# A recommender tower on eight cores: another fold, another last tile, another form of the two last layers

## What was changed

The fold of tiles 0 to 6 becomes three contiguous additions on VectorE in three successive slots (384, 128 and 128 columns), and its relu moves to ScalarE, some slots later. In the last tile the owners of the banks are swapped, so that it ends in a ScalarE bank, which is now the short one (three fields); the last fold is five additions and a maximum with a tile of zeros, on VectorE, in an order that takes the accumulators and the last bank first and GpSimd's total later. The second top layer is turned: h1 is the stationary operand, the 256 outputs are columns, and both h1 and the weights are split in a high and a low fp32r part (12 passes); ScalarE makes the high part of the weights at slot 59 and GpSimd the low part after its additions for tile 5. The bias comes in by a product with a row of ones. The last layer is one instruction on VectorE: relu, times the weights, row sum; the store goes out from 64 partitions. The products that only keep TensorE busy near the end are fp32r over 256 columns, fewer of them.

```diff
-          "SSVVSSSVVS", "SSVVSSSVVS", "SVSVSVSVSV", "SVSVSVSVSV"]
+          "SSVVSSSVVS", "SSVVSSSVVS", "SVSVSVSVSV", "VSVSVSVSVS"]
...
-FOLD_AT = [14, 26, 36, 46, 58, 66, 76]
-SUM_AT = [24, 45, 47, 67, 67, 78]
+FOLD_STEPS = 3
+FOLD_AT = [14, 26, 36, 46, 57, 65, 75]
+RELU_AT = [18, 30, 39, 49, 62, 69, 79]
+SUM_AT = [24, 45, 47, 67, 67, 76]
+TOP_HIGH_AT = 59
+TOP_LOW_AFTER = 5
...
-WARM_LAST, WARM_P2 = 14, 3
+WARM_LAST, WARM_P2 = 6, 2
...
-    short = [owner[t].index("V") if t < LAST else owner[t].rindex("V") for t in range(TILES)]
+    short = [owner[t].index("V") if t < LAST else owner[t].rindex("S") for t in range(TILES)]
...
-            sp.dma_start(out.rearrange("b a -> a b"), y_row[:]).then_inc(out_sent, 16)
+            sp.dma_start(out, y_col[:]).then_inc(out_sent, 16)
...
+                if t == TOP_LOW_AFTER:
+
+                    pool.wait_ge(top_hi_done, 1)
+                    nc.gpsimd.tensor_tensor(wt2_lo[:], wt2[:], wt2_hi[:].bitcast(F32), ALU.subtract
+                                            ).then_inc(top_lo_done, 1)
...
+            def stay_warm(count):
+
+                for _ in range(count):
+                    nc.tensor.matmul(warm_bank, w2_hi[:, 0:P], w2_hi[:, 0:UNIT_COLS],
+                                     start=True, stop=True)
...
-            keep_warm(x1_bank, WARM_LAST)
+            pe.wait_ge(acc_done, accs_by(v_banks - 2))
+            stay_warm(WARM_LAST)
+
+            pe.wait_ge(scaled_done, s_banks)
+            pe.wait_ge(zero_set, 2)
+            nc.tensor.matmul(h2_bank, ones_row[:], bt2[:], start=True, stop=False, skip_group_check=True)
             sum_over_d(LAST)
-
-            pe.wait_ge(scaled_done, s_banks)
-            keep_warm(row_bank, WARM_P2)
+            stay_warm(WARM_P2)
...
-            for half, done in enumerate((h1_act_done, h1_dve_done)):
-                pe.wait_ge(done, 1)
-                for u in range(T2):
-                    for i in range(half * T1 // 2, (half + 1) * T1 // 2):
-                        last = nc.tensor.matmul(h2_bank[u][:, 0:B], wt2[:, i, u * P:(u + 1) * P], h1[:, i, :],
-                                                start=(i == 0), stop=(i == T1 - 1), skip_group_check=True)
...
-            for u in range(T2):
-                last = nc.tensor.matmul(row_bank[0:1, 0:B], wt3[:, u:u + 1], h2[:, u, :],
-                                        start=(u == 0), stop=(u == T2 - 1))
-            last.then_inc(row_full, 1)
+            pe.wait_ge(top_lo_done, 1)
+            for half in range(2):
+
+                pe.wait_ge(h1_hi_done, half + 1)
+                for i in range(half * T1 // 2, (half + 1) * T1 // 2):
+                    nc.tensor.matmul(h2_bank, h1_hi[:, i, :], wt2_hi[:, i, :], start=False, stop=False,
+                                     skip_group_check=True)
+                    nc.tensor.matmul(h2_bank, h1_hi[:, i, :], wt2_lo[:, i, :], start=False, stop=False,
+                                     skip_group_check=True)
+            pe.wait_ge(h1_lo_done, 2)
+            for i in range(T1):
+                last = nc.tensor.matmul(h2_bank, h1_lo[:, i, :], wt2_hi[:, i, :], start=False, stop=(i == T1 - 1),
+                                        skip_group_check=True)
+            last.then_inc(h2_full, 1)
...
+            def relu_x2(t):
+
+                act.wait_ge(fold_step, FOLD_STEPS * (t + 1))
+                after(act, p2_full, t - X2_RING + 1)
+                nc.scalar.activation(x2[t % X2_RING][:], x2_sum[t % 2][:], ACT.Relu).then_inc(x2_done, 1)
...
+                    if slot in RELU_AT:
+                        relu_x2(RELU_AT.index(slot))
+                    if slot == TOP_HIGH_AT:
+
+                        act.wait_ge(top_in, 16 * TOP_DMAS)
+                        nc.scalar.activation(wt2_hi[:], wt2[:], ACT.Copy).then_inc(top_hi_done, 1)
...
-                sum_blocks(x2_sum[t % 2][:], t, blocks).then_inc(fold_step, 1)
-
-                dve.wait_ge(fold_step, 2 * t + 1)
-                after(dve, p2_full, t - X2_RING + 1)
-                nc.vector.tensor_scalar(x2[t % X2_RING][:], x2_sum[t % 2][:], 0.0, None, ALU.max).then_inc(fold_step, 1)
+            def fold(t, step):
+
+                done = FOLD_STEPS * t + step
+                if step == 0:
+                    dve.wait_ge(acc_done, accs_until(t + 1))
+                    dve.wait_ge(pool_step, pool_until(t + 1))
+                    add(folded[t % 2][:], sums[t % 2][:, 0:3, :], sums[t % 2][:, 3:6, :]).then_inc(fold_step, 1)
+                elif step == 1:
+                    dve.wait_ge(fold_step, done)
+                    add(folded[t % 2][:, 0, :], folded[t % 2][:, 0, :], folded[t % 2][:, 1, :]).then_inc(fold_step, 1)
+                else:
+                    dve.wait_ge(fold_step, done)
+                    after(dve, x2_done, t - 1)
+                    add(x2_sum[t % 2][:], folded[t % 2][:, 0, :], folded[t % 2][:, 2, :]).then_inc(fold_step, 1)
+
+            def fold_last():
...
+                dve.wait_ge(acc_done, accs_until(TILES))
+                dve.wait_ge(scaled_done, s_banks)
+                add(one, accs, ends[:, 0:2, :]).then_inc(fold_step, 1)
+                dve.wait_ge(fold_step, done + 1)
+                add(one[:, 0, :], one[:, 0, :], ends[:, 2, :]).then_inc(fold_step, 1)
+                dve.wait_ge(pool_step, pool_until(TILES))
+                add(two, total[:, 0:2, :], total[:, 2:4, :]).then_inc(fold_step, 1)
+                dve.wait_ge(fold_step, done + 3)
+                add(two, one, two).then_inc(fold_step, 1)
+                dve.wait_ge(fold_step, done + 4)
+                add(x2_sum[LAST % 2][:], two[:, 0, :], two[:, 1, :]).then_inc(fold_step, 1)
+                dve.wait_ge(fold_step, done + 5)
...
+                nc.vector.tensor_tensor(x2[LAST % X2_RING][:], x2_sum[LAST % 2][:], zero[:], ALU.max
+                                        ).then_inc(x2_done, 1)
...
+            dve.wait_ge(h2_full, 1)
+            dve.wait_ge(top_in, 16 * TOP_DMAS)
+            nc.vector.scalar_tensor_tensor(out=y_terms[:], in0=h2_bank, scalar=0.0, in1=wt3[:], op0=ALU.max,
+                                           op1=ALU.mult, accum_out=y_col[:]).then_inc(y_done, 1)
```

More of the change, by code:

```diff
@@ L138, in build @@
     N1, N2 = w_top1.shape[1], w_top2.shape[1]
-    T1, T2 = N1 // P, N2 // P
+    T1 = N1 // P
     CTX = ctx_t.shape[0]
@@ L193, in build @@
         wt2 = sb("wt2", [P, T1, N2])
-        wt3 = sb("wt3", [P, T2])
-        bt2 = sb("bt2", [P, T2])
+        wt2_hi = sb("wt2_hi", [P, T1, N2], F32R)
+        wt2_lo = sb("wt2_lo", [P, T1, N2], F32R)
+        wt3 = sb("wt3", [B, N2])
+        bt2 = sb("bt2", [1, N2])
+        ones_row = sb("ones_row", [1, B])
         ctx_sb = sb("ctx_sb", [CTX + 1, B])
@@ L213, in build @@
         sums = [sb(f"sums{i}", [P, LAST_BANKS.stop, S]) for i in range(2)]
+        folded = [sb(f"folded{i}", [P, 3, S]) for i in range(2)]
         x2_sum = [sb(f"x2_sum{i}", [P, S]) for i in range(2)]
+        last_sums = sb("last_sums", [P, 4, S])
+        zero = sb("zero", [P, S])
         x2 = [sb(f"x2_{i}", [P, S]) for i in range(X2_RING)]
@@ L218, in build @@
         p2_t = sb("p2_t", [S, B])
-        h1 = sb("h1", [P, T1, B])
-        h2 = sb("h2", [P, T2, B])
-        y_row = sb("y_row", [1, B])
+        h1_hi = sb("h1_hi", [P, T1, B], F32R)
+        h1_lo = sb("h1_lo", [P, T1, B], F32R)
+        y_terms = sb("y_terms", [B, N2])
+        y_col = sb("y_col", [B, 1])
         y_banks = {o: psum(f"y_banks_{o}", [P, RING[o] * BANK]) for o in "VS"}
@@ L231, in build @@
         h1_bank = [bank[:, 0:T1 // 2 * B] for bank in (turn_bank, y_bank["V"][v_banks % RING["V"]])]
-        h2_bank = [y_bank["S"][0], y_bank["S"][1]]
-        row_bank = y_bank["S"][2]
+        h2_bank = y_bank["S"][0][0:B, 0:N2]
+        warm_bank = y_bank["V"][(v_banks - 2) % RING["V"]][:, 0:UNIT_COLS]
         idx_loaded = sem("idx_loaded")
@@ L270, in build @@
         fold_step = sem("fold_step")
+        x2_done = sem("x2_done")
+        zero_set = sem("zero_set")
+        top_hi_done = sem("top_hi_done")
+        top_lo_done = sem("top_lo_done")
         p2_full = sem("p2_full")
@@ L273, in build @@
         h1_full = sem("h1_full")
-        h1_act_done = sem("h1_act_done")
-        h1_dve_done = sem("h1_dve_done")
+        h1_hi_done = sem("h1_hi_done")
+        h1_lo_done = sem("h1_lo_done")
         h2_full = sem("h2_full")
-        h2_act_done = sem("h2_act_done")
-        h2_dve_done = sem("h2_dve_done")
-        row_full = sem("row_full")
         y_done = sem("y_done")
@@ L346, in _ @@
             sp.dma_start(wt2[:], w_top2.rearrange("(t p) n -> p t n", p=P)).then_inc(top_in, 16)
-            sp.dma_start(wt3[:], w_top3).then_inc(top_in, 16)
+            sp.dma_start(wt3[:], w_top3.rearrange("n a -> a n").broadcast_to([B, N2])).then_inc(top_in, 16)
             sp.dma_start(wt1_ctx[CTX:CTX + 1, :], b_top1.rearrange("(a n) -> a n", a=1)).then_inc(top_in, 16)
```

(77 more changed lines are left out.)

## The computation

```python
e = jnp.stack([tbl_f[ids[:, f]] for f in range(39)], axis=1)          # (512, 39, 16)
def layer(x0, xk, W, b):
    return relu(jnp.einsum('bhd,bmd,shm->bsd', xk, x0, W) + b[None, :, None])
x1 = layer(e, e, W1, b1)                                              # 128 maps
x2 = layer(e, x1, W2, b2)                                             # 128 maps
z = jnp.concatenate([x1.sum(-1), x2.sum(-1)], -1)                     # p1, p2
h = jnp.concatenate([z, dense_ctx], axis=1)                           # 272 columns
h = jnp.maximum(h @ W_top1 + b_top1, 0.0)                             # 512
h = jnp.maximum(h @ W_top2 + b_top2, 0.0)                             # 256
y = h @ W_top3                                                        # 1
```

## The kernel as it stood

| | |
|---|---|
| median of 3 runs | 120.83 us |
| profiled execution, span of the slowest core | 119.5 us (cores 116.5 to 119.5) |
| busy, TensorE / VectorE / ScalarE / GpSimd | 97.2 / 96.8 / 67.0 / 75.6 us |
| chain that ended last, by engine | VectorE 57%, TensorE 22%, issue 10%, DMA 7% |
| of it the strided reduction of the fold, L770 | 9% of the span |
| mean of one such reduction | 1645 ns x8 |

### Profiler output for the unedited kernel

How to read it: one execution, slowest core, us unless ns; L and a number is a source line. 1 busy time by engine, 2 the same in 40 slices (tenths; PEclk the granted TensorE clock), 3 DMA queues, 4 the chain that set the end, 5 groups by cost and what they waited for, 6 DMA issues and landing times.

```text
span 119.5 us, 1721 instructions; the slowest of 8 cores (116.5 to 119.5 us)
## 1 busy us (share of the span) xinstructions
PE 97.2 (81%) x500; PEld 81.5 (68%) x500; DVE 96.8 (81%) x247; ACT 67.0 (56%) x213; POOL 75.6 (63%) x53
## 2 busy tenths in 40 slices
PE   0499109998549996996999599599999999999992
PEld 0499009985427975684878386489888886887991
DVE  1004899889999999999999999999949999998101
ACT  4003603649409948698395499488499866730010
POOL 1788995007984999498989567637929978930000
PEclk9999985599999999999999999999999999997555
DMA  1879996000000000000100038100000000000000
GB/s 25 153 204 260 218 208 173 0 0 0 3 2 11 3 0 6 0 0 5 8 0 0 6 96 218 54 0 5 0 5 0 0 0 0 0 5 3 0 0 0
DMA packets 5550, 5.00 MB, mean 42 GB/s; under 512 B 1363, under 2 KB 5011, under 8 KB 5540
## 3 DMA queue, kind: packets, MB, share of 16 engines
q1 hardware_dynamic: 4900, 4.72, 15.4%
q0 software_dynamic: 640, 0.17, 2.0%
HBM read 4.88 MB, written 0.00 MB: 41 GB/s over the span
## 4 chain that ended last, share of the span: by engine, by line
DVE 57%; PE 22%; issue 10%; DMA 7%; POOL 2%; ACT 0%; DVEq 0%
DVE sums L832 21%; DVE x_sum L770 9%; DVE prod L730 6%; DMA gathered<-table,row_idx 6%; DVE x L718 6%; PE x_bank L472 4%; DVE pair_lo L747 4%; PE y_banks_S L583 3%; DVE w_lo L296 3%; PE y_banks_V L442 2%; POOL gathered L367 2%; DMA idx_in<-idx 2%; DVE first_rest L700 1%; PE y_banks_S L525 1%; PE turn_bank L442 1%
## 5 line engine op out<-in xcount | busy, mean ns | idle before, releaser
L649 ACT ACTIVATE scaled<-y_banks_S,x 128x128 f32<-128x128 f32 x176 | 48.7, 395 | 5.5 <-PE y_banks_S L525 4.9
L832 DVE SCALAR_TENSOR_TENSOR sums<-y_banks_V,x,sums 128x128 f32<-128x128 f32 x116 | 31.8, 340 | 0.6 <-PE y_banks_V L525 0.5
L393 POOL TENSOR_TENSOR pool_sum<-scaled 128x1024 f32<-128x1024 f32 (+1 forms) x8 | 18.1, 2268 | 10.0 <-ACT scaled L649 9.9
L367 POOL DMA_INDIRECT gathered<-table,row_idx x20 | 21.2, 1061 | 4.8 <-issue 3.8
L520 PE MATMUL y_banks_S<-w_hi,x_hi 128*128 128x512 f32 x45 | 18.9, 421 | 1.9 <-DVE w_lo L296 1.6
L393 POOL TENSOR_TENSOR pool_sum<-pool_sum,scaled 128x1024 f32<-128x1024 f32 (+1 forms) x8 | 15.9, 1989 | 4.4 <-ACT scaled L649 3.9
L525 PE MATMUL y_banks_S<-w_hi,x_lo 128*128 128x512 f32 x45 | 17.8, 395 | 0.0
L521 PE MATMUL y_banks_S<-w_lo,x_hi 128*128 128x512 f32 x45 | 17.7, 393 | 0.0
L533 PE MATMUL x_bank<-ident_f 128*128 128x128 f32 x65 | 11.6, 354 | 4.8 <-DMA ident_f<-ident 4.8
L520 PE MATMUL y_banks_V<-w_hi,x_hi 128*128 128x512 f32 (+1 forms) x35 | 13.9, 397 | 0.5 <-DVE sums L832 0.5
L533 PEld LDWEIGHTS x_bank<-ident_f 128*128 128x128 f32 x65 | 10.7, 189 | 4.8 <-DMA ident_f<-ident 4.8
(11 more groups left out here) (73 smaller groups left out, 149.5 us busy)
## 6 DMA issues: line engine op xcount, KB each, us to landing
w_f<-w_t SPq DMA_DIRECT2D x16, 128.0 KB, 5.2
wt<-w_top SPq DMA_DIRECT2D x2, 512.0 KB
w_sum<-w_a SPq DMA_DIRECT2D x1, 448.0 KB, 5.8
w_other<-w_b SPq DMA_DIRECT2D x1, 448.0 KB, 6.7
w_f<-w_t SPq DMA_DIRECT2D x4, 112.0 KB
gathered<-table,row_idx POOLq DMA_INDIRECT x20, 2.7
ident_f<-ident SPq DMA_DIRECT2D x1, 64.0 KB, 3.5
b_rows<-b SPq DMA_DIRECT2D x1, 64.0 KB
```

The lines of the kernel that those rows point to most:

```text
L367: nc.gpsimd.indirect_dma_start(out=gathered[:, n, :], out_offset=None, in_=table, in_offset=bass.IndirectOffsetOnAxis(ap=row_idx[:, n:n + ...
L393: nc.gpsimd.tensor_tensor(to, one, other, ALU.add).then_inc(pool_step, 1)
L649: last = nc.scalar.activation(to[:, f * S:(f + 1) * S], y_bank["S"][n % RING["S"]][:, f * S:(f + 1) * S], ACT.Copy, scale=x0[:, t, first + ...
L832: nc.vector.scalar_tensor_tensor(out=acc, in0=y, scalar=x, in1=b2_rows[:] if start else acc, op0=ALU.mult, op1=ALU.add).then_inc(acc_done, 1)
```

## Measured

The edit cost 13.4% of the run time.

The changed kernel is slower: the ratio to the kernel before is 1.134 (95% interval 1.126 to 1.142), about 137 us against 120.85. (Its four runs took 136.8, 137.8, 141.6 and 142.0 us, median 139.74; in the two long ones one or two cores ran some 4 to 6 us behind the rest, and these two are left out of every comparison, as are two of the four runs of the first experiment, at 131.2 and 131.3 us.) The profiled execution has a span of 136.0 us on its slowest core, 131.9 to 136.0 over the cores, where before had 116.5 to 119.5.

A forecast was written before the change was run, and what follows sets the result against it. From about 89 us VectorE was taken to set layer 2's pace, at the end running behind TensorE. Last tile's x2, second top layer, last layer and store: 120.83 - 3.5 - 0.7 - 0.8 + 0.2, near 116.0 us, range 114.0 to 118.6.

The forecast's parts named there:

- A fold as three contiguous additions of 0.8 to 0.95 us together: Layer 2, VectorE: 384 + 128 + 128 elements in that time; each of seven folds gives back 0.7 to 1.7 us.
- The fold at 96.00 us: Layer 2, kernel before: reduction of 1.47 us, relu, 1.14 us of "issue"; next product only at 98.67 us.
- The relu leaves VectorE, a gain: Layer 2 folds: relu off VectorE, part of the 0.7 to 1.7 us each of seven folds gives back.
- GpSimd's extra subtraction of 2.6 us as the price: Low half of the second top weights, on GpSimd already busy 8.81 of 10 us; takes part of the gain back.
- near 121.6 us if it went the other way: Tile 6's fold waits for GpSimd, ScalarE waits at its relu, banks stay full: 121.6 us; slower given 0.08.
- GpSimd's load of 8.81 of 10 us: GpSimd's busy time in the kernel before, onto which the subtraction of about 2.6 us would come.
- the release of the last fold: Last tile: GpSimd's last addition was expected to release the last fold and take part of the gain back; unsized.
- x2 of the last tile 3.5 us earlier: End of layer 2: TensorE finishing earlier and a shorter last fold together make x2 ready some 3.5 us earlier.
- 2 us of it by TensorE finishing earlier: Layer 2: shorter folds let TensorE finish 2 us earlier, little of it between 90 and 100 us.
- Second top layer near 2.7 us: Behind x2: 12 split passes over 256 columns take about 2.7 us, against 16 passes in 3.43 us; term 0.7.
- last layer 0.8 us less: Kernel's end: one row sum replaces relu, last matmul and copy, 0.8 us less.
- The store at 0.2 us more: Kernel's end: storing from 64 partitions may cost 0.2 us more.

The follow-up runs named there:

- the first experiment: Changed kernel with the fold of tiles 0 to 6 put back to one strided reduction on VectorE, relu left on ScalarE: 125.6 and 125.8 us.

## Review

### Why the prediction was wrong

The main cause of the measured time is the new fold: its additions on VectorE have both inputs in SBUF and stand still while GpSimd runs an addition. They took 24.1 us for seven tiles, and 8.5 us with GpSimd's additions cut to one column. With the strided reduction put back alone, the kernel took 125.7 us instead of about 137. The second cause is the store of 64 single values from 64 partitions; with that mended alone it took 132.2 us. With both undone it took 120.9 us, the time of before.

- **A fold as three contiguous additions of 0.8 to 0.95 us together.** This step failed. The prediction took 653 ns as the upper bound for 546 columns and read a price off the number of columns; that figure is a mean over products of 546 and of 234 columns, and those of 546 alone took 912. The additions took 3.4 us a fold, and 1.2 us a fold with GpSimd's additions cut, so even undisturbed they are dearer than forecast. The strided reduction and its relu on VectorE took 15.4 us for the seven tiles before. The reduction looked dear by its stride, but it held 1.51 to 1.56 us beside a busy GpSimd. The fold at 96.00 us, on which the prediction built, had the warning. Its 1.14 us of "issue" is the relu, which takes 0.23 us in other places; here it takes 1.25 and ends at 98.75, behind the end of a GpSimd addition at 98.67:

```profile
96.27 2.40 POOL L393 TENSOR_TENSOR pool_sum<-scaled 128x1024 f32<-128x1024 f32 x1 [0.83 <-ACT scaled L649]
97.50 1.25 DVE L784 TENSOR_SCALAR x<-x_sum 128x128 f32<-128x128 f32 x1
```

- **The relu leaves VectorE, a gain.** It left, but ScalarE then waited 14.2 us in front of its relus for additions that were late, with its banks standing. With the relu back on VectorE and the additions kept, the kernel took 135.7 us; with the reduction back and the relu on ScalarE the wait was 0.3 us. The place of the relu was not the cause.
- **GpSimd's extra subtraction of 2.6 us as the price, near 121.6 us if it went the other way.** This strongest other way had the right neighbours, VectorE waiting, ScalarE in order, banks full, and the wrong source. The subtraction took 2.4 us, and the fold alone in the kernel before, without it, took 133.4 us. GpSimd's load of 8.81 of 10 us was read as its queue; it was also the time in which VectorE's additions are shut out. Nor did GpSimd's last addition become the release of the last fold: with both causes undone it ended at 107.21 us, and the fold used its result at 107.74.
- **x2 of the last tile 3.5 us earlier, 2 us of it by TensorE finishing earlier.** In the changed kernel layer 2's last product ended at 118.08 us against 105.04 (slowest cores), 13.0 us later. With both causes undone it ended at 105.55, so the 2 us did not come even then. The short last fold worked: from that product to x2 ready it is 3.7 us against 5.25, and of the 3.5 us 1.0 were left. Then 1.9 more than before passed until the sum over d was copied: TensorE was still at six keep-busy products and the bias, which stand ahead of that sum in its order. That gave the gain back.
- **Second top layer near 2.7 us, last layer 0.8 us less.** Both right: the 12 split passes took 2.65 us, and from their end to the issue of the store it is 0.48 us against 1.31.
- **The store at 0.2 us more.** Mis-sized: from its issue to the end it is 7.0 us against 1.5. The queue waited 6.1 us for the landing against 0.9 before, and 0.8 with the 64 results turned into two rows of 128 bytes.

### What to carry to other kernels

Before a reduction on VectorE is replaced by additions of two SBUF tensors, look at what GpSimd runs at that moment. Beside an addition of 2.4 us on GpSimd, an addition of 128 columns took up to 2.46 us. A single input in SBUF did not protect either: a relu of 128 columns took up to 2.05 us there (0.23 otherwise), a copy of 19 columns up to 1.93 (0.18 otherwise). The strided reduction and multiply-adds with an input in PSUM took their usual time. A mean over several shapes whose members range from 390 to 1685 ns is no price for a new instruction; look at minimum, maximum and neighbours in time. Turn a column of results into rows before it is stored. Products that only keep TensorE busy delay what stands behind them in its order; moving them behind what the end waits for was not tried here.

### What the runs showed of the hardware

- A VectorE addition with two SBUF inputs shows the time in which it is shut out as its own busy time: 275 to 2464 ns for the same 128 columns. The view of waits shows no wait of these additions for GpSimd, and the chain calls the time "issue"; the ends of the two instructions, 0.14 us apart, give it away.
- Behind the issue of a store of 64 values of 4 bytes from 64 partitions the queue waited 6.1 us (5.5 to 6.7 over the cores), behind two rows of 128 bytes 0.8 us, and behind one row of 256 bytes 0.9. The Trainium skill (DMA: Bandwidth & Descriptors, section "Specifications") has transfers below 512 bytes written by reading and writing back. All three stores lie below that, so it alone does not explain the difference. The store of single values is 80 packets, against 4 and 2, and they are recorded within 0.4 us; what fills the 5 us between them and the signal of the landing stays open.
- The losses are not only the blocked time: the additions took 8.7 us more than reduction and relu had taken, and layer 2 ended 13.0 us later. ScalarE's wait of 14.2 us and a granted clock of 0.77 (110 to 120 us), where before had 1.00 (100 to 107.6 us), go along with the rest on the slowest core. Neither is needed: with the relu on VectorE, without that wait, the kernel took 135.7 us, and with the fold alone in the kernel before it took 133.4 us at a granted clock of 1.00. How much each adds was not measured apart.
